# Graph network kernel: paced POOL transfers in the node pass, look-ups kept in widened table rows, indices kept in SBUF

**Trace summary.** How to read it: one execution, slowest core, us unless ns; L and a number is a source line. 1 busy time by engine, 2 the same in 40 slices (tenths; PEclk the granted TensorE clock), 3 DMA queues, 4 the chain that set the end, 5 groups by cost and what they waited for, 6 DMA issues and landing times. The chain is left out here.

```text
span 7998.2 us, 105530 instructions
## 1 busy us (share of the span) xinstructions
PE 5521.4 (69%) x23702; PEld 3198.5 (40%) x23702; DVE 4414.9 (55%) x11923; ACT 3460.6 (43%) x7591; POOL 4207.6 (53%) x4317
## 2 busy tenths in 40 slices
PE   3544559999999346664567366768879996666665
PEld 2222226666666112332333133445546553233332
DVE  5322228888888258675667488944434443333333
ACT  2322228888887256453445245632222222222222
POOL 5777777771000320563554455345556554666665
PEclk8765569999999678777677678878989998888888
DMA  5433337777665355554455367745556664333332
GB/s 154 133 103 106 114 109 231 236 231 243 243 238 203 122 160 161 153 160 120 147 165 159 117 210 233 243 143 159 166 155 205 200 196 131 100 104 100 104 104 82
DMA packets 873056, 1288.61 MB, mean 161 GB/s; under 512 B 290838, under 2 KB 343799, under 8 KB 866139
## 3 DMA queue, kind: packets, MB, share of 16 engines
q1 hardware_dynamic: 729954, 1051.71, 40.0%
q0 software_dynamic: 142688, 232.29, 12.2%
HBM read 634.34 MB, written 654.88 MB: 161 GB/s over the span
## 5 line engine op out<-in xcount | busy, mean ns | idle before, releaser
L1477 POOL DMA_INDIRECT g_xs<-table,g_gi x1048 | 1061.8, 1013 | 1185.3 <-DMA g_gi<-lookups 448.3
L1771 POOL DMA_INDIRECT n_xs<-table,n_gi x1176 | 1186.7, 1009 | 922.2 <-DMA n_gi<-lookups 428.0
L1914 DVE TENSOR_TENSOR_SCAN n_dT<-n_km,n_dT,bank 128x512 f32<-128x512 uint8 x291 | 372.0, 1278 | 1544.8 <-PE bank L1799 704.7
L694 PE MATMUL bank<-n_xT,gat_w 128*128 128x512 f32 (+1 forms) x1176 | 634.0, 677 | 200.8 <-issue 182.8
L713 PE MATMUL bank<-n_zT,wn 128*128 128x512 f32 (+1 forms) x1176 | 608.3, 653 | 146.4 <-issue 138.5
L1782 POOL DMA_INDIRECT out_dram<-n_xn,n_eo x392 | 431.4, 1101 | 329.0 <-ACT n_xn L1896 208.8
L1073 POOL DMA_INDIRECT g_xs<-table,en_src_first x128 | 120.9, 945 | 908.1 <-DMA en_src_first<-in_src_lookups_dram 869.4
L1874 ACT ACTIVATE n_eT<-bank,edge_b 128x512 f32<-128x512 f32 x294 | 202.1, 687 | 820.6 <-PE bank L1816 496.2
L886 DVE COPY n_ro<-bank 128x512 f32<-128x512 f32 (+1 forms) x392 | 258.9, 686 | 490.7 <-remote 312.1
L873 DVE COPY n_ro<-bank 128x512 f32<-128x512 f32 x392 | 257.7, 681 | 405.7 <-remote 308.3
L662 POOL DMA_INDIRECT p_lk<-node_map,p_gi x392 | 396.2, 1011 | 124.1 <-issue 114.4
(11 more groups left out here) (274 smaller groups left out, 13541.2 us busy)
## 6 DMA issues: line engine op xcount, KB each, us to landing
table<-n_ro SPq DMA_DIRECT2D x768, 256.0 KB
g_gb<-decays SPq DMA_DIRECT2D x294, 256.0 KB
n_xd<-table SPq DMA_DIRECT2D x294, 256.0 KB
table<-g_xn SPq DMA_DIRECT2D x196, 256.0 KB
g_xo<-table SPq DMA_DIRECT2D x196, 256.0 KB
edge_feats<-n_eT SPq DMA_DIRECT2D x196, 256.0 KB
table<-n_xn SPq DMA_DIRECT2D x196, 256.0 KB
n_ea<-edge_feats SPq DMA_DIRECT2D x196, 256.0 KB
```

The costliest lines, as they stand in the source:

```text
L694: T.matmul(banks[2 + m][:, :, 0:p], lhsT=gat_w[:, m, :], rhs=xT[m][g][:, :, 0:p], start=True, stop=True).then_inc(d_mm[m], 1)
L1477: q.indirect_dma_start(out=xs[g % XR][:, u, :], out_offset=None, in_=tables[l], in_offset=bass.IndirectOffsetOnAxis(ap=gi[(g - G0) % 6][:, ...
L1771: q.indirect_dma_start(out=xs[g][:, u, :], out_offset=None, in_=tables[L], in_offset=bass.IndirectOffsetOnAxis(ap=gi[g][:, u, slot_word:sl ...
L1914: V.tensor_tensor_scan(in_order(dT[g][:, :]), kept(g), in_order(flat_banks[1]), 0.0 if begins(g) else carry(dT[g.before(1)]), ALU.mult, AL ...
```

**Timings so far.**

| what | value |
| --- | --- |
| time, median of 3 runs | 8019.77 us (7979.41 to 8038.38) |
| the profiled execution's own time | 8000.0 us |
| span of the profiled execution | 7998.2 us |
| busy: PE, DVE, ACT, POOL | 5521.4, 4414.9, 3460.6, 4207.6 us |
| mean granted TensorE clock | 0.825 of full speed |
| DMA, mean | 161 GB/s, 1288.61 MB |

**Task.**

```python
h = relu(layernorm(x))
# three GAT layers, self loops included
for m in range(3):
    z = h @ Ws[m]
    e = leaky_relu((z @ a_src[m])[src] + (z @ a_dst[m])[dst], 0.2)
    alpha = softmax of e over the edges of each dst
    h = h + sigmoid(segment_sum(alpha * z[src], dst) + bias[m])
x = x + h
h = relu(layernorm(x))
# three edge/node layers
for l in range(3):
    e = relu(concat(h[src], h[dst], e_before) @ We[l] + be[l])
    agg = segment_sum(e * edge_weight, dst)
    h = relu(concat(h, agg) @ Wn[l] + bn[l])
return x + h
```

**Modification.** POOL's part of the node pass becomes straight code. In the first 98 steps it gathers the rows of x of one edge group a step, two transfers after ScalarE's first gate of that step and two after its normalised rows; SP stores them. In the next 98 steps it scatters, in the same pairs, an 8-byte pair of slot numbers per edge tile. The target of the scatter is no longer `node_map`: the rows of `tables[0]` grow from 128 to 136 words, and the words behind the channels hold the pair. A copy from DRAM to DRAM on ScalarE's queue first fills those words of all nodes. The separate look-ups are gone: a gather of a source row in GAT layer 0 brings the pair along, and DVE copies it into `look`, which stays in SBUF and gives the later passes their indices. Source, target and output indices stay in SBUF as well, so SP loads no index words group by group. The 32 early gathers of the edge pass now wait, group by group, until each group has landed.

```diff
-    tables = [dram("table0", [N, C])] + ...
+    tables = [dram("table0", [N, W])] + ...            # W = C + 8, MW = 2, WM = W // MW
+    table0_pairs = tables[0].rearrange("n (k w) -> (n k) w", w=MW)
 # node pass, SP
+                    def store_x(g):
+                        e = g.c
+                        if e < GE:
+                            sp.wait_ge(p_gx[e % UX], 16 * U * (e // UX + 1))
+                            sp.dma_start(slot_rows(raw_rows, g), edge_rows[e % UX][:, :, :]).then_inc(p_rs[e % UX], 16)
 # node pass, POOL
-                    pipeline(q, GE, [(0, load_records), (1, gather_x), (2, store_x)], UX)
-                    for k in range(UX):
-                        q.wait_ge(p_mp[k], 16 * U * ((GE - k + UX - 1) // UX))
-                    pipeline(q, GE, [(0, load_src), (1, look_up), (2, store_lookups)], UX)
+                    def gather_x(e, us):
+                        for u in us:
+                            t = e * U + u
+                            q.indirect_dma_start(
+                                out=edge_rows[e % UX][:, u, :], out_offset=None, in_=x,
+                                in_offset=bass.IndirectOffsetOnAxis(ap=dst_ix[:, t:t + 1], axis=0))\
+                             .then_inc(p_gx[e % UX], 16)
+                    def scatter_slots(e, us):
+                        for u in us:
+                            t = e * U + u
+                            q.indirect_dma_start(
+                                out=table0_pairs, out_offset=bass.IndirectOffsetOnAxis(ap=map_ix[:, t:t + 1], axis=0),
+                                in_=slot_pair[:, t, :], in_offset=None,
+                                bounds_check=N * WM - 1, oob_is_err=False).then_inc(p_mp, 16)
+                    for e in range(GE):
+                        q.wait_ge(d_sg[0], e + 1)
+                        if e >= UX:
+                            q.wait_ge(p_rs[e % UX], 16 * (e // UX))
+                        gather_x(e, (0, 1))
+                        q.wait_ge(done1, e + 3)
+                        gather_x(e, (2, 3))
+                    q.wait_ge(slots_set, 16)
+                    for e in range(GE):
+                        q.wait_ge(d_sg[0], GE + e + 1)
+                        scatter_slots(e, (0, 1))
+                        q.wait_ge(done1, min(GT, GE + e + 3))
+                        scatter_slots(e, (2, 3))
+                    q.wait_ge(p_mp, 16 * NT)
 # node pass, ScalarE's queue
+                        a.dma_start(tables[0][:, C:W], node_slots).then_inc(slots_set, 16)
 # edge pass, POOL, after the four gathers of each of the first 32 groups
+                            q.wait_ge(first_gathered[g], 16 * U)
 # GAT passes
-                gi = of_ring(f"g{l}_gi", 6, (P, U, MW), i32, c2)
+                            if l == 0:
+                                V.tensor_copy(look[:, g * U:(g + 1) * U, :], xs[g % XR][:, :, C:C + MW]).then_inc(looked, 1)
-                            landed(q, ix, g - G0)
                             ready(q, scaled, g - XR + 1)
+                            if l == 0:
+                                ready(q, looked, g - XR + 1)
-                                        ap=gi[(g - G0) % 6][:, 0, u:u + 1] if l == 0 else gi[(g - G0) % 6][:, u, LASTS:LASTS + 1], axis=0)).then_inc(gx[g % XR], 16)
+                                        ap=src_ix[:, t:t + 1] if l == 0 else look[:, t, LASTS:LASTS + 1], axis=0))\
+                                 .then_inc(gx[g % XR], 16)
 # net passes
-                        pipeline(sp, GE, [(0, load_indices), (2, load)]
-                                 + ([(4, load_mid), (10, load_slots)] if last_layer else [(6, store_feats), (8, store_rows)]), UE)
+                        pipeline(sp, GE, [(2, load)] + ([(4, load_mid)] if last_layer else [(6, store_feats), (8, store_rows)]), UE)
-                            q.wait_ge(ix[b], g.uses())
-                            after(q, src_t, g, UE)
+                            ready(q, src_t, g - UE + 1)
-                        pipeline(q, GE, [(1, gather)] + ([(12, scatter)] if last_layer else []), UE)
+                        flat(GE, [(0, gather)] + ([(11, scatter)] if last_layer else []))
```

More of the change, by code:

```diff
@@ L15 @@
 BJ = 7
+MW = 2
+W = C + 8
+WM = W // MW
 BP = NB // BJ
@@ L32 @@
 ER, ED = 16, 13
-assert MAPP * MAPN == N and TP * TU == TAIL and BP * BJ == NB and BP <= P and (NM - 1) * P * MU + LP * MU == N and LP <= P and GE % SG == 0
+assert W % MW == 0 and C % MW == 0 and WM * (N + 1) < 1 << 24 and MAPP * MAPN == N and TP * TU == TAIL and BP * BJ == NB and BP <= P and (NM - 1) * P * MU + LP * MU == N and LP <= P and GE % SG == 0
 LAYERS = 3
@@ L40 @@
 LN_LAG, NSC = 16, 3
[L41 to L45, removed]
+LASTS, FIRSTS = range(2)
 UE = 6
-UX = 4
+UX = 3
 class Turn:
@@ L168, in dram @@
         return nc.dram_tensor(name, shape, dt, kind="Internal").ap()
-    tables = [dram("table0", [N, C])] + [dram(f"table{l}", [ROWS, C]) for l in range(1, 2 * LAYERS)]
+    tables = [dram("table0", [N, W])] + [dram(f"table{l}", [ROWS, C]) for l in range(1, 2 * LAYERS)]
+    table0_pairs = tables[0].rearrange("n (k w) -> (n k) w", w=MW)
     own0 = dram("own0", [EP, C])
@@ L174, in build @@
     mid_rows = dram("mid_rows", [EP, C])
-    records = dram("records", [GE, P, U * NF])
-    node_map = dram("node_map", [N, MW], i32)
-    lookups = dram("lookups", [GE, P, U, MW], i32)
+    node_slots = dram("node_slots", [N, W - C])
+    out_rows = dram("out_rows", [P, NT], i32)
+    last_marks = dram("last_marks", [GE, P, U])
     keep_rows = dram("keep_rows", [1, EP + U * P], u8)
@@ L218, in build @@
         flat_banks = [b[:, :, :].rearrange("p u e -> p (u e)") for b in banks]
+        src_ix = sb("src_ix", [P, NT], i32)
+        dst_ix = sb("dst_ix", [P, NT], i32)
+        map_ix = sb("map_ix", [P, NT], i32)
+        slot_pair = sb("slot_pair", [P, NT, MW])
         ident = sb("ident", [P, P])
@@ L251, in build @@
             numbers = sb("numbers", [MAPP, MAPN], f32, c1)
-            map_rows = sb("map_rows", [MAPP, MAPN, MW], i32, c1)
+            map_rows = sb("map_rows", [MAPP, MAPN, W - C], f32, c1)
             tmp = sb("tmp", [P, 3, NT], f32, c1)
-            rec = sb("rec", [P, NT, NF], f32, c1)
+            last_mark = sb("last_mark", [P, NT], f32, c1)
+            out_row = sb("out_row", [P, NT], i32, c1)
             row_i = sb("row_i", [GE, U * P], i32, c1)
@@ L318, in _ @@
                     v.wait_ge(s_mc, 1)
-                    for k in MAPPED:
+                    for k in (LASTS, FIRSTS):
                         do(V.tensor_copy(map_rows[:, :, k], numbers[:, :]))
@@ L384, in _ @@
                     seen()
-                    do(V.tensor_copy(rec_i[:, :, OUTL], tmp[:, 0, :]))
-                    do(V.tensor_copy(rec_i[:, :, OUTF], tmp[:, 1, :]))
+                    do(V.tensor_scalar(tmp[:, 0, :], tmp[:, 0, :], float(WM), float(C // MW), ALU.mult, ALU.add))
+                    do(V.tensor_copy(out_row[:, :], tmp[:, 1, :]))
+                    seen()
+                    do(V.tensor_copy(map_ix[:, :], tmp[:, 0, :]))
                     mark["records"] = n[0]
@@ L476, in _ @@
                     sp.wait_ge(s_dv, mark["records"])
-                    sp.dma_start(records.rearrange("g p w -> p g w"),
-                                 rec[:, :, :].rearrange("p (g u) f -> p g (u f)", u=U)).then_inc(s_st, 16)
-                    sp.wait_ge(s_st, 16 * (2 * LAYERS + 7))
+                    sp.dma_start(out_rows, out_row[:, :]).then_inc(s_st, 16)
+                    with nc.allow_non_contiguous_dma("marks of each group's edges"):
+                        sp.dma_start(last_marks.rearrange("g p u -> p g u"),
+                                     last_mark[:, :].rearrange("p (g u) -> p g u", u=U)).then_inc(s_st, 16)
+                    sp.wait_ge(s_st, 16 * (2 * LAYERS + 8))
         end_phase()
@@ L531, in build @@
         c_mm, c_re, c_tr, c_rw = (sems(f"c_{k}", 3) for k in ("product", "relu", "back", "rows"))
-        p_es, p_gx, p_mp, p_rs = (sems(f"p_{k}", UX) for k in ("records", "gathered", "mapped", "rows_stored"))
-        p_gi, p_lk, p_ls = (sems(f"p_{k}", UX) for k in ("src_loaded", "looked_up", "lookups_stored"))
+        p_gx, p_rs = (sems(f"p_{k}", UX) for k in ("gathered", "rows_stored"))
+        slots_set, p_mp = sem("node_slots_set"), sem("p_mapped")
         with ExitStack() as c2:
@@ L548, in build @@
             ro = [ring(f"n_ro{m}_", 2) for m in range(5)]
-            es = [sb(f"p_es{k}", [P, U, NF], f32, c2) for k in range(UX)]
-            gi = [sb(f"p_gi{k}", [P, U], i32, c2) for k in range(UX)]
-            lk = [sb(f"p_lk{k}", [P, U, MW], i32, c2) for k in range(UX)]
             edge_rows = [sb(f"p_rows{k}", [P, U, C], f32, c2) for k in range(UX)]
@@ L560, in macro_rows @@
             def macro_rows(t, g, first=0):
-                return t[ds(macro(g).at(P * MU) + first, parts(g) * MU), :].rearrange("(p u) c -> p u c", u=MU)
```

(93 more changed lines are left out.)

77 lines of the change are left out of this document (21 added, 56 removed).

**After the run.** The edit saved 12.1% of the run time.

The changed kernel takes 7052.9 us (median; 7006.82 to 7095.99) against 8022.27 us of the kernel before: ratio 0.8791, 95% interval 0.8762 to 0.882. That is about 970 us less, outside the range that was forecast. The profiled execution has a span of 7095.9 us (7998.2 before), at a mean granted clock of 0.873 (0.825).

A forecast was written before the change was run, and what follows sets the result against it. The prediction took POOL's free-running gathers and scatters to slow the node pass, with PE at a low clock. It summed 8020 - 600 (slow stretch) + 200 (new costs) - 20 (index loads) = 7600 us, range 7250 to 8050.

The forecast's parts named there:

- the step that held: Node pass: if loss follows POOL's traffic density, four transfers a step instead of 24 recover most of 600 us.
- 600 us saved on the crawl: Node pass, 400 to 1200 us: 23 steps of 35 us lose about 26 us each; most of that goes.
- 200 us of new costs: Node pass: table copy, smaller row pieces, a raw-row store and four transfers every step; 1 us a step, some 200 us.
- look-ups cost almost nothing: Node pass, 1250 to 1650 us: 9.2 us a step with look-ups against 8.9 us with POOL nearly idle.
- the index loads behind the node pass: After the node pass: rings of 20 and 6 groups mostly hide POOL's waits of 448 and 428 us; 20 us gained.
- The strongest way to the other side: Node pass: gathers alone keep PE's clock low, pacing spreads slow steps; 1,300 us more, 8,700 us total; slower overall 0.20.

**Why the prediction was too timid.**

The forecast was 7600 us (7250 to 8050), faster. The kernel became faster, by more than twice the 420 us that were forecast, to 7052.9 us, below the range.

**The main cause, and the step that held.** The kernel gains most because POOL's transfers in the node pass no longer run one after another without a wait: the set-up and node pass became 687.5 us shorter, of 902 us in all in the two profiled executions. In the kernel before, POOL gathered rows of x and scattered node records in the node pass without waiting for anybody, eight indirect transfers in a row with about 1.5 us of other work between the rows. For 800 us the pass crawled at 35 us a step of 512 nodes (44 PE instructions) with TensorE at a granted clock of 0.60, against 9 us a step afterwards. The forecast said that this stretch would go when four transfers are paced by each step, and it did: 9.5 us a step with the gathers, 8.8 us with the scatters. That the pace is the cause was shown by taking it away: with gathers and scatters free again in the old order, and nothing else of the change undone but the store's queue, a step took 112 us and the kernel 7907 us, where the kernel before took 7750 us on the same chip. Free scatters alone brought the pass to 128 us a step with the DMA engines busy for 0.08 of the time, so the crawl isn't lack of bandwidth.

The low clock is not the root either. In that stretch, at clock 0.50, PE was busy for 68 of 400 us; its work for a step grew from 8.7 to 21.6 us, which leaves most of a step of 128 us unexplained. When POOL was idle between bursts of 80 transfers, the clock was 0.98 to 1.00 before each burst, 1.00 in its first 10 us, and 0.52 or 0.53 over the rest of it. In the burst of gathers ScalarE and then PE ran out of work while it still stood at 1.00, and it fell behind that.

**The first miss: the size of the gain in the node pass.** The forecast was 600 us saved on the crawl less 200 us of new costs, 400 us; the pass became 687.5 us shorter. Both terms were off.

- The crawl was counted over 400 to 1200 us only. It had begun earlier: PE had executed 611 instructions by 400 us before, and 1188 after. At 1200 us the kernel before stood at 611 + 1006 = 1617, which the changed kernel reaches at about 400 + 429 / 4.65 = 492 us (its rate in 300 to 900 us is 2793 / 600). So it is 708 us ahead there, and ends the pass 687.5 us earlier.
- The new costs, 1 us a step by guess, came to 9.5 - 8.8 = 0.7 us in the 98 steps with gathers, some 65 us, and nothing in the other half. DMA was busy 0.86 in the gather half, and PE still 567 of 600 us. What the copy into the widened table costs by itself no run shows.

**The second miss: which transfers slow the pass.** The forecast read from the profile that look-ups cost almost nothing and took the gathers and scatters to be the harmful ones. The reading of the stretch was right (9.2 us a step with look-ups), the reason wrong. In bursts of 80 without a pause, look-ups, gathers and scatters each let through two steps in 100 us: no difference. One of the two ran in the first 10 us, beside the first eight or nine transfers; after that a step took 110 us with the look-ups, 122 us with the gathers and 124 us with the scatters. Nor is it POOL's load that the forecast could have gone by: POOL was busy for 0.80 of the time at 9.2 us a step, 0.77 at 24.6, 0.79 at 35, 0.75 at 112 and 0.74 at 128. What set the look-ups apart before was their pattern: four, then two direct transfers of 0.59 us with a short wait. In order of the step time: 9.2 us with that pattern; 24.6 us with four gathers and one direct store; 35 us with eight transfers, a store and a load; 112 us with eight and a store; 128 us with no pause. So a step is the slower the more indirect transfers POOL issues for each direct one. These patterns come from different kernels, and no run changed the pattern alone, so the order is not shown to be a law.

**The third miss: the edge pass was left out of the sum.** It fell from 385.7 to 281.7 us. The forecast gave the new wait after each group of early gathers no term at all. It looks like the same mechanism: in the kernel before, 68 of the pass's 588 PE instructions ran in the 165 us in which POOL gathered, at clock 0.53, and 520 in the 221 us after. With that wait removed again the pass took 398 us, although the engines' busy times are almost the same (PE 176 and 168 us, ACT 202 both times).

**The fourth miss: the index loads behind the node pass.** The forecast gave them 20 us, because rings of buffers would hide them. The net passes became 143 us shorter, and with only their index loads and POOL's wait for them put back the kernel took 7170 us, about 120 us more by the ratios to the kernel before. Its net passes took 2700 us, 113 us more than the same passes without index loads in another run on that chip (2588 us). The ring of six groups of index words didn't hide these loads: POOL waited 524 us for them again. Why they land so late was not looked into. In the GAT passes, whose index words also had a ring of six groups but whose gathered rows have rings of 20 and 32, the same removal brought nothing (2146 us before, 2179 us after).

**The strongest way to the other side**, that pacing would spread the slow steps over the whole pass, did not occur: four transfers at once, or two and two, left the step at 9 to 10 us.

**What stays open** is how POOL's issue holds up the others. The trace shows where: results of PE reach ScalarE and DVE late. With the scatters alone freed, DVE took up PE's transposes 60.8 us after PE had started them, and ScalarE, which waited for PE alone, others 71.8 us after, the last 44.8 us of it idle, while PE went on within 0.1 us of the end of an instruction of ScalarE. The Trainium skill, "SBUF — State Buffer", section "Who interferes with whom", names the port pair that DVE and GpSimd share as the only place of contention between engines' ports and says "PE and ACT never wait on anyone". The trace gives no sign of that port: DVE's copies took 0.69 us beside the free scatters and 0.65 us after them, its additions of two SBUF operands 0.63 us both times. ScalarE's wait of up to 44.8 us was for signals of PE, and no run shows a port in it. Which path the late signals share with POOL's work was not found, and the ends of PE's instructions are modelled in the trace, so it can't tell a late signal from a late end.

**What to carry to other kernels.**

A POOL queue that runs far ahead of its consumers isn't free: look for stretches in which every compute engine is idle with waits that the profile ascribes to nothing or to "remote", with the granted clock falling, and see whether POOL is issuing indirect transfers back to back there. A wait that spreads them over the steps (here four a step of 9 us) or a wait for each group's landing costs an instruction or two a group; the two stretches that got one became 790 us shorter, of 900 us in all. Count such a stretch from where it begins, not from where it is at its worst, and look for the same pattern in every pass.

**What was not expected of the hardware.**

- 80 indirect transfers issued without a pause, each about 1 us of POOL's time, let two steps of the pass through in 100 us, where 11 would pass, and one of the two in the first 10 us; 32-byte reads, 512-byte reads and 8-byte writes did the same.
- An indirect transfer costs POOL about the same whatever it moves: 0.95 us on average for the 32-byte reads in these bursts, 0.94 for the 512-byte reads, 0.98 for the 8-byte writes. The Trainium skill, "Perfetto Trace Analysis", section "DMA Instruction — SWDGE (GPSIMD)", says that the profiled time of such an instruction ends when the descriptors are written and not when the data has moved; the equal times of 8-byte and 512-byte rows agree.
- With DMA busy for 0.86 and 278 GB/s the node pass lost only 0.7 us a step.
